# Routing beside the attention jobs, and expert tiles interleaved with the end and the start of attention

### What does this kernel compute?

```python
x = x + encoder(ln(x))     # 4 layers; each: x += mha(ln1(x)), x += ffn(ln2(x)); then a final layernorm
x = x + moe(ln(x))
x = x + rope_attention(ln(x))            # 16 heads of 8, causal
x = x + moe(ln(x))

def moe(x):                              # 8 experts, the same weights both times
    xh = project_to_ball(x @ Wp + bp)
    dist = arccosh(1 + 2 * |xh - c|**2 / ((1 - |xh|**2) * (1 - |c|**2) + EPS))
    top_v, top_i = top_k(-dist, 2)
    w = softmax(top_v)
    return sum over the two picks e of  w_e * (gelu(x @ W1[e] + b1[e]) @ W2[e] + b2[e])
```

### What was edited?

The two groups of a layer have six and two streams, with 31 and 15 tiles. Every engine's program is put together by one function, `order`: the encoder's iterations up to the last job's last chunk; then `tiles_order`, which interleaves the 46 tiles of both groups with the remaining 80 positions of the attention phase (its tail) and, in the first layer, 17 positions of the rope prologue; then the rope jobs, and the second layer's tiles in the same way. All eight streams are routed at fixed positions of the attention iterations: in the first layer stream m two iterations after encoder job 24 + m began, so that six are routed beside encoder jobs and two beside tiles. VectorE's routing chain is cut into several steps at positions of their own. The multiplication, the addition and the residual addition of the final layernorm go from VectorE to GpSimd. The tiles' up-projection has two banks in place of four; the routing matmuls have banks of their own. Four combines lie between the tiles; the other four lie in the rope jobs or, in the second layer, after the last tile.

```diff
-GROUPS = 2
-GS = JOBS // GROUPS
+STREAMS = (6, 2)
+GROUPS = len(STREAMS)
 TILE = 256
-CAP = GS * T
-TILES = (2 * CAP + E * (TILE - 1)) // TILE
-SPARE_TILES = TILES - 2 * CAP // TILE
-GROWS = E * CAP + SPARE_TILES * TILE
-STEPS = 15
+CAPS = tuple(n * T for n in STREAMS)
+GTILES = tuple((2 * n + E * (TILE - 1)) // TILE for n in CAPS)
+GROWS = tuple(E * n + (k - 2 * n // TILE) * TILE for n, k in zip(CAPS, GTILES))
+GBASE = (0, GROWS[0])
+ETILES = sum(GTILES)
 WN = 2 * FT * P + FT + D
 DEEP = 6
 CLEAR = N_ALIBI * H * T // D
-CLEARS = -(-GROUPS * GROWS // CLEAR)
+CLEARS = -(-sum(GROWS) // CLEAR)
+TAIL_LEAD, TAIL_RATE = 4, 1.5
+HEAD_LAG = 13
...
-        xload = resid[:].rearrange("p k (t d) -> p k t d", t=TT)
-        xpT, sqT = qk[:, 0, :], qk[:, 1, :]
+        xload = rtmp[:, 0, :].rearrange("p (t d) -> p t d", t=TT)
+        xpT, sqT = xnT2[:], (rtmp[:, 1, :], ap_sb[:, 0:T])
...
-        bankT, bankX = bank[0], bank[1]
-        bankH, bankY = [bank[2:4], bank[4:6]], bank[6:8]
+        bankX, bankH, bankY = bank[0], bank[1:3], bank[3:5]
+        bankT = [bankF, bankR]
...
-                if tail:
-                    tail_steps((i - jobs) * CHUNKS + pos, tail)
-        def tail_steps(n, route):
-            for m in range(GS):
-                k, off = divmod(n - TAIL_START - m * STREAM_GAP, STEP_GAP)
-                if off == 0 and 0 <= k < STEPS:
-                    route(m, k)
-        TAIL_START, STREAM_GAP, STEP_GAP = -50, 18, 2
-        def iterations(eng, base, jobs, job_a, job_b, extras, tail):
...
+        def order(encoder, rope, tile, finish):
+            for n in range(-2 * CHUNKS, ENC * CHUNKS):
+                encoder(n // CHUNKS, n % CHUNKS)
+            tiles_order(0, lambda n: encoder(ENC + n // CHUNKS, n % CHUNKS), tile, finish,
+                        lambda n: rope(-2 + n // CHUNKS, n % CHUNKS))
+            for n in range(-2 * CHUNKS + 2 * GTILES[1] - HEAD_LAG, JOBS * CHUNKS):
+                rope(n // CHUNKS, n % CHUNKS)
+            tiles_order(1, lambda n: rope(JOBS + n // CHUNKS, n % CHUNKS), tile, finish, None)
+        def tiles_order(round_, tail, tile, finish, head):
+            p = 0
+            for h in range(2 * ETILES):
+                while p < min(2 * CHUNKS, TAIL_LEAD + TAIL_RATE * h):
+                    tail(p)
+                    p += 1
+                tile(round_, h // 2, h % 2)
+                q = h - 2 * GTILES[0]
+                if q >= 0:
+                    finish(round_, q)
+                    if head and q >= HEAD_LAG:
+                        head(q - HEAD_LAG)
+            finish(round_, 2 * GTILES[1])
...
+        def group(S):
+            return GROUPS * (S // JOBS) + (S % JOBS >= STREAMS[0])
+        ROUTE = ENC - JOBS
+        COMBINE_FROM, COMBINE_EVERY = (HEAD_LAG - 2, 7), 6
+        COMBINE = {4: (-2, 25), 5: (-2, 35), 6: (-1, 10), 7: (-1, 20)}
+        COMBINE_BESIDE = 4
...
+            def up(round_, i):
+                n = round_ * ETILES + i
+                pe.wait_ge(exT_ready, n + 1)
+                for ft in range(FT):
+                    if n >= 1 and ft % 2 == 0:
+                        pe.wait_ge(egelu_done, FT * (n - 1) + ft + 2)
+                    mm(bankH[ft // 2][:, (ft % 2) * TILE:(ft % 2 + 1) * TILE], W1[i % DEEP][:, ft * P:(ft + 1) * P],
+                       xcols[n % 2], start=True, stop=True).then_inc(eh_ready, 1)
...
                     last = v.tensor_scalar(row, row, rmv[:, t, 0:1], rrstd[:, t:t + 1], ALU.subtract, ALU.mult)
-                ch.link(last)
-                fw = fin_sb[:, 0:D].unsqueeze(1).broadcast_to([P, TT, D])
-                fb = fin_sb[:, D:2 * D].unsqueeze(1).broadcast_to([P, TT, D])
-                ch.link(v.tensor_tensor(rows, rows, fw, ALU.mult))
-                ch.link(v.tensor_tensor(rows, rows, fb, ALU.add))
-                dve.wait_ge(xr_loaded[M % 2], 16 * (M // 2 + 1))
-                ch.link(v.tensor_tensor(rows, rows, xload[:, M % 2, :, :], ALU.add))
-                ch.end()
+                last.then_inc(rfin_step, 1)
...
+                    route = ((route_layernorm, -1, 19), (route_apply, -1, 22), (distances, -1, 30), (distances_2, -1, 32),
+                             (distances_3, -1, 33), (nearest, -1, 34), (nearest_2, -1, 35), (picked, -1, 36),
+                             (places, -1, 38), (weights, -2, 1))
+                    extras += [(lambda b, j, what=what: what(JOBS + j), rel, (pos, 1)) for what, rel, pos in route]
+                    extras += [(lambda b, j, S=S, i=i: combine(S) if j == i + 2 else None, 2, (pos, 1))
+                               for S, (i, pos) in COMBINE.items()]
+                else:
+                    route = ((route_layernorm, 0), (final_apply, 3), (second_layernorm, 7), (route_apply, 10),
+                             (distances, 19), (distances_2, 21), (distances_3, 22), (nearest, 23), (nearest_2, 24),
+                             (picked, 26), (places, 34), (weights, 36))
+                    extras += [(lambda b, j, what=what: what(j - ROUTE) if j >= ROUTE else None, -2, (pos, 1))
+                               for what, pos in route]
+                return lambda i, pos: position(base, i, pos, jobs, maxima, None, extras)
...
+            def finish(round_, q):
+                S, at = divmod(q - COMBINE_FROM[round_], COMBINE_EVERY)
+                if at == 0 and 0 <= S < COMBINE_BESIDE:
+                    combine(round_ * JOBS + S)
+                if round_ == 0 and q == HEAD_LAG - 1:
                     rope_ln()
-                else:
-                    for m in range(GS, JOBS):
-                        combine(JOBS + m)
+                if round_ == 1 and q == 2 * GTILES[1]:
+                    for S in range(JOBS + COMBINE_BESIDE, 2 * JOBS):
+                        combine(S)
...
+            def final_rows(M):
+                rows = xs[:, M * TT:(M + 1) * TT, :]
+                fw = fin_sb[:, 0:D].unsqueeze(1).broadcast_to([P, TT, D])
+                fb = fin_sb[:, D:2 * D].unsqueeze(1).broadcast_to([P, TT, D])
+                pool.wait_ge(rfin_step, 4 * M + 1)
+                g.tensor_tensor(rows, rows, fw, ALU.mult).then_inc(rfin_step, 1)
+                pool.wait_ge(rfin_step, 4 * M + 2)
+                g.tensor_tensor(rows, rows, fb, ALU.add).then_inc(rfin_step, 1)
+                pool.wait_ge(rfin_step, 4 * M + 3)
+                pool.wait_ge(xr_loaded, 16 * (M + 1))
+                g.tensor_tensor(rows, rows, xload, ALU.add).then_inc(rfin_step, 1)
...
+                    route = ((lambda S: route_rsqrt(2 * S), 1), (final_rows, 4), (lambda S: route_rsqrt(2 * S + 1), 8),
+                             (norm_root, 20), (picked_root, 27)) + tuple(
+                                 (lambda S, k=k: scatter(S, k), 35 + k) for k in range(TT))
+                    extras += [(lambda b, j, what=what: what(j - ROUTE) if j >= ROUTE else None, -2, (pos, 1))
+                               for what, pos in route]
                 else:
-                    rsqrt(ln_index(base, 0))
-                    extras += [(lambda b, j: gather(j) if j >= GS else None, 3, (20, 1))]
-                iterations(pool, base, jobs, None, None, extras, lambda m, k: route(1 if rope_job else 0, m, k))
-            def expert_tile(gg, i, half_tile):
+                    route = ((lambda S: route_rsqrt(JOBS + S), -1, 20), (norm_root, -1, 31), (picked_root, -1, 37)) + tuple(
+                        (lambda S, k=k: scatter(S, k), -2, 1 + k) for k in range(TT))
+                    extras += [(lambda b, j, what=what: what(JOBS + j), rel, (pos, 1))
+                               for what, rel, pos in route]
+                    extras += [(clear_alibi, 2, (0, 1))]
+                    extras += [(lambda b, j, S=S, i=i: gather(S) if j == i + 2 else None, 2, (pos - 8, 1))
+                               for S, (i, pos) in COMBINE.items()]
...
+            def load_tile(round_, i):
+                g, slot = i // GTILES[0], i % DEEP
+                at = i - g * GTILES[0]
+                if round_ == 0 and i == 0:
+                    sp.wait_ge(e_packed, 64)
+                if at == 0:
+                    sp.wait_ge(table_ready, GROUPS * round_ + g + 1)
+                    for n in range(2):
+                        sp.wait_ge(x_scattered[n], 16 * TT * (round_ * JOBS + (STREAMS[0], JOBS)[g]))
+                if i >= DEEP:
+                    sp.wait_ge(ey_added, round_ * ETILES + i - DEEP + 1)
+                elif i in (0, 4):
+                    sp.wait_ge(pv_done, QUADS * (ENC + round_ * JOBS) - (1 if i == 0 else 0))
+                e = sp.value_load(table[g][0:1, 0, at:at + 1], min_val=0, max_val=E - 1)
+                r = sp.value_load(table[g][0:1, 1, at:at + 1], min_val=0, max_val=sum(GROWS) - TILE)
+                sp.dma_start(xrows[slot], x_rows[bass.ds(r, TILE), :].rearrange("(h p) d -> p h d", p=P)).then_inc(w_loaded[slot], 16)
```

(155 more changed lines are left out.)

452 lines of the change are left out of this document (175 added, 277 removed).

### Where does the old version spend its time?

How to read it: one execution, slowest core, us unless ns; L and a number is a source line. 1 busy time by engine, 2 the same in 40 slices (tenths; PEclk the granted TensorE clock), 3 DMA queues, 4 the chain that set the end, 5 groups by cost and what they waited for, 6 DMA issues and landing times.

```text
span 3017.7 us, 51445 instructions
## 1 busy us (share of the span) xinstructions
PE 2467.5 (82%) x19022; PEld 1507.0 (50%) x19022; DVE 1908.4 (63%) x5273; ACT 1473.8 (49%) x2646; POOL 1015.4 (34%) x1233
## 2 busy tenths in 40 slices
PE   3789998989989999998999976568958888856883
PEld 2354555545555455554555533467824444425783
DVE  6877776777767777677676755452267877643412
ACT  0356666666566655666566552223404444523341
POOL 5232332323323233232332234234213434342444
PEclk9799999999999999999999986788969999967896
DMA  4253332332322323323221200445622222004473
GB/s 112 67 154 97 91 113 72 96 104 81 115 78 87 114 81 97 94 85 99 72 66 48 73 19 15 126 129 179 186 76 64 78 60 74 23 20 154 140 243 106
DMA packets 158011, 285.51 MB, mean 95 GB/s; under 512 B 22265, under 2 KB 111993, under 8 KB 156025
## 3 DMA queue, kind: packets, MB, share of 16 engines
q1 hardware_dynamic: 149376, 264.25, 28.5%
q0 software_dynamic: 8384, 17.97, 2.1%
HBM read 227.35 MB, written 95.96 MB: 107 GB/s over the span
## 4 chain that ended last, share of the span: by engine, by line
PE 56%; DVE 18%; POOL 8%; ACT 8%; issue 5%; DMA 3%; SPq 2%; POOLq 0%; ACTq 0%; DVEq 0%
PE bank L524 13%; PE bank L496 8%; PE bank L510 7%; DVE mx L1124 5%; PE bank L629 5%; PE bank L647 5%; PE bank L582 4%; PE bank L589 4%; POOL big L1388 3%; ACT big L726 3%; PE bank L498 3%; PE bank L540 1%; PE bank L555 1%; ACT L726 1%; ACT OT L732 1%
## 5 line engine op out<-in xcount | busy, mean ns | idle before, releaser
L726 ACT ACTIVATE big<-bank 128x512 f32<-128x512 f32 x1600 | 932.2, 599 | 963.8 <-PE bank L510 961.1
L1124 DVE TENSOR_REDUCE mx<-bank 128x4 f32<-128x512 f32 x1600 | 1053.8, 684 | 500.0 <-PE bank L498 495.3
L1388 POOL TENSOR_SCALAR_AFFINE_SELECT big<-big 128x768 f32<-128x768 f32 (+1 forms) x640 | 406.5, 660 | 1190.7 <-ACT big L726 1190.6
L496 PE MATMUL bank<-KS,QS 96*128 96x512 bf16 (+3 forms) x2560 | 700.9, 314 | 88.6 <-DMA KS<-part_scr 50.7
L510 PE MATMUL bank<-QS,KS 99*128 99x512 bf16 (+3 forms) x2560 | 630.3, 309 | 88.2 <-ACT big L726 84.9
L524 PE MATMUL bank<-big,V 128*9 128x512 f32 (+3 forms) x5120 | 472.2, 466 | 53.0 <-POOL big L1388 46.2
L496 PEld LDWEIGHTS bank<-KS,QS 96*128 96x128 bf16 x2560 | 256.4, 100 | 503.4 <-DVE mx L1124 235.8
L498 PE MATMUL bank<-mask_a,ident_b 128*128 128x128 bf16 x2560 | 499.6, 227 | 0.0
L510 PEld LDWEIGHTS bank<-QS,KS 99*128 99x128 bf16 x2560 | 217.2, 100 | 221.3 <-ACT big L726 146.6
L498 PEld LDWEIGHTS bank<-mask_a,ident_b 128*128 128x128 bf16 x2560 | 260.4, 102 | 64.4 <-issue 37.6
L784 ACT ACTIVATE big<-bank,big 128x256 f32<-128x256 f32 x368 | 151.5, 471 | 253.0 <-PE bank L647 252.9
(11 more groups left out here) (208 smaller groups left out, 2730.6 us busy)
## 6 DMA issues: line engine op xcount, KB each, us to landing
big<-e_pack SPq DMA_DIRECT2D x92, 578.0 KB, 4.6
QS<-part_scr SPq DMA_DIRECT2D x480, 96.0 KB
KS<-part_scr SPq DMA_DIRECT2D x480, 96.0 KB
part_scr<-parts SPq DMA_DIRECT2D x80, 384.0 KB, 2.5
x_rows<-in_alibi SPq DMA_DIRECT2D x47, 384.0 KB, 5.1
y_rows<-in_alibi SPq DMA_DIRECT2D x47, 384.0 KB, 5.6
big<-x_rows SPq DMA_DIRECT2D x92, 128.0 KB, 2.5
y_rows<-big SPq DMA_DIRECT2D x92, 128.0 KB, 2.8
```

The lines of the kernel that those rows point to most:

```text
L496: mm(bk[:, col:col + w], Q[0:ROW_MAX, hh, t * P:(t + 1) * P], K[0:ROW_MAX, hh, 0:w], start=True, stop=False)
L726: A(dst, src, ACT.Exp).then_inc(exp_done, 1)
L1124: v.tensor_reduce(dst, src, axis=AX.X, op=ALU.max).then_inc(a_used, 1)
L1388: g.affine_select(out=blocks, in_=blocks, compare_op=ALU.is_ge, fill=0.0, base=0, pattern=[[0, n], [1, P]], channel_multiplier=-1).then_in ...
```

### How fast was the old version?

| | before |
|---|---|
| median of 3 runs | 3020.53 us (3012.97 to 3024.63) |
| the profiled execution's own time | 3019.48 us |
| its span | 3017.7 us |
| PE busy | 2467.5 us (82%) |
| PE weight loads busy | 1507.0 us (50%) |
| DVE busy | 1908.4 us (63%) |
| ACT busy | 1473.8 us (49%) |
| POOL busy | 1015.4 us (34%) |
| mean granted TensorE clock | 0.909 of full speed |

### What happened to the run time?

New time over old: 0.9692, so faster.

The changed kernel takes 2925.44 us (median of 4 runs, 2923.56 to 2926.33); the kernel before, in the same series, 3017.7 us (4 runs, 3012.97 to 3024.63). The ratio is 0.9692, 95% interval 0.967 to 0.9713: 92 us saved, where 108 to 112 had been forecast; the time lies in the stated range.

The account below looks back on a forecast made before the run. TensorE sets the attention jobs' pace, VectorE close behind; nothing is full between attention and tiles. Savings 70 + 15 + 55 + 37 less prices 30 + 35 give 112 us, so about 2910 us, range 2850 to 2970.

Parts of the forecast that it names:

- the price of routing beside the encoder jobs: Six encoder jobs: routing adds 5 us each, 30 us in all, as VectorE's work of 38 us a job gets to 50.
- its way to a slower kernel: Routing's waits delay VectorE's maxima, 16 us on some 14 jobs; tiles no faster: 224 lost, at most 200 saved, 3045 us; slower 0.06.
- The credit for the last encoder job: Last encoder job, slowed by routing before: 48 exponentials took 100 us where the steady encoder's rate gives 63, so 37 saved.
- The price in the rope jobs: About six rope jobs: routing adds 6 us each, 35 us in all, as VectorE's work of 41 us a job gets to 52.
- The hidden prologue: Rope prologue, first layer: 17 of its 80 positions run between tiles, saving 15 of its 68 us.
- The terms for the tiles: Last exponential to last tile: first layer 320 us becomes 250, 70 saved; second layer about 287 becomes 232, 55 saved.
- The allowance of 40 us for gaps and a low clock: Both tile stages: 40 us added to 172 us of tiles and the tail's TensorE work, about 36 us first layer, 20 second.
- the gathers after the last tile stay: End of the kernel: the gathers after the last tile remain, with no saving counted.

### Why was the prediction right, and which of its terms were wrong?

**The direction and the total were right.** The forecast was 2910 us, 2850 to 2970; measured were 2925.4 us, 92 us or 3.1% less than before. The main cause is that TensorE stands idle far less around the expert tiles. The stages from the last exponential to the last tile went from 326.0 to 233.0 us and from 288.6 to 197.7 us, 184 us together. Two things make them up. With the whole attention tail put back ahead of the tiles, and all else as changed, the kernel took 2992.35 us and these stages 272.1 and 218.2 us: 60 us of the 184 are the overlap. The other 124 us are there without the overlap. The traces put about 110 of them between the first tile and the last, which lie 244 us apart in layer 1 and 220 in layer 2 before, and 184 and 169 us with the tail put back. Before, the first 23 tiles of layer 1 came 6.6 us apart, while the second group was routed between them and TensorE waited 33 us for VectorE's routing steps; then no tile ended for 17 us, and the last 23 came 3.6 us apart. With the tail put back, no stream is routed between tiles, and the first 36 come 3.7 us apart. So routing that no longer lies between the tiles is the likely cause of most of the 124 us; no run changed it alone. The Trainium skill, "Perfetto Trace Analysis", section Optimization Strategy, says that a kernel with regimes bound by different engines may gain by interleaving them. By that rule the 60 us are what the interleaving of tail and tiles gives here, and the trace agrees: from the last exponential to the last tile of the second layer the granted clock is 0.97, with the tail put back it is 0.92, with 0.64 in the tail by itself.

**The step that failed: the price of routing beside the encoder jobs.** The prediction put it at 5 us a job, 30 in all, from VectorE's added busy time, and credited 37 us for the last encoder job, which routing had slowed before: a gain of 7 us. Measured, the encoder ended 80.9 us later. The last six encoder jobs took 425 us in place of 349, and a routed one 71 on the mean against 54 for an unrouted one, so the price is about 17 us a job. The added work was forecast well: VectorE is busy 174 us of 240, or 52 us a job, where 50 had been forecast. But it is only 73% busy, and GpSimd 44%, so busy time could not show the price. What the term lacked is the waiting in the engines' orders. GpSimd issues eight scatters 1.26 us apart, and the causal masking behind them starts late, and with it the product with V; with seven of eight scatters left out the encoder ended 37.5 us earlier. That is from the fastest of four executions; by the medians the whole kernel gained 34 to 36 us. With part of VectorE's routing chain left out (about 5.3 us a stream) the encoder ended 15 us earlier, and with both left out 46.6 us earlier. So a little over half of the 81 us is shown to lie in these two; the rest was not isolated. Some of it, and some of what these runs gave back, is the clock: it was 0.89 in the routed jobs, 0.97 in the steady encoder and 0.96 with the scatters left out, and the mean matmul took 130, 120 and 121 ns; at 0.89 that is an estimated 4 us a job. The prediction had named the waits in VectorE's order as its way to a slower kernel, at 16 us a job, and had not counted them. The size was about right for the encoder, but it did not look at GpSimd's order at all, and the kernel was not slower for it because the tiles, which that path took to run no faster, gave 184 us.

**The credit for the last encoder job was read too high.** The 37 us came from 48 exponentials in 100 us, 1760 to 1860 us, but the last of them ends at 1849.7 us, so 10 of the 100 us lie behind it and are counted again in the stage that follows. The last job took 80 us where others took 54, so 26 us were there to gain. Of these 16 came back: after the change the last job still takes 64 us.

**The price in the rope jobs was right in size.** Forecast were 35 us, less 15 for the hidden prologue, so 20; the stage grew by 21.5 us. Here VectorE's chain is what counts, as the prediction had it: with part of it left out the stage fell from 526.0 to 498.9 us, and with seven of eight scatters left out it did not move (525.2). One wait went with it, TensorE's for the last step of VectorE's selection, 16.7 us in 250; the granted clock of that stretch rose from 0.89 to 0.99. How much is VectorE's busy time and how much this wait was not told apart.

**The hidden prologue gave nothing that can be measured.** Forecast were 15 us saved by 17 positions of the rope prologue that run between tiles. With none of the prologue between the tiles the kernel took 2928.76 us, which is not told apart from 2925.44. The interleaved positions shortened the rope stage by 15 us, as forecast (with it the rope jobs' own price is 21.5 + 15, so 36), and the tiles' stage was 11.5 us longer for it.

**The terms for the tiles were too small, and the end was left out.** Forecast were 70 and 55 us for the two stages of tiles; measured were 93.0 and 90.9. The allowance of 40 us for gaps and a low clock was too large in the second layer: the stage of 197.7 us has TensorE busy for 187, at clock 0.97. The prediction said that the gathers after the last tile stay, but that end shrank from 48.9 to 36.3 us: 24 of them are left after it where there were 32. Two of the last four streams belong to the group whose tiles are done early, and the eight gathers of one of them are out before the last tile. These misses, 23 + 36 + 13 = 72 us in favour of the change, stand against 88 in the encoder and 1.5 in the rope stage. That misses this large nearly cancel, 72 against 89, is luck; the total is nearer than its terms, and the range held because of it.

### What carries over to other kernels?

Work moved beside a busy phase is priced by the queues that it joins, not by the idle share of its engines: look on every engine, GpSimd's too, for the instruction of the main path that stands behind it, here masking behind eight scatters, and try to spread a burst so that each piece fits between two such instructions (no run here tried it). Interleaving a phase of short dependent steps with one that keeps TensorE full gains idle time of the first: here 60 us, where TensorE was idle for about 45 of 86 us in one tail and 23 of 50 in the other. Keep such steps out of the full phase where their waits stop it: the tiles came 6.6 us apart with routing between them and 3.7 without. Where the places are already paid for in order, as with 17 positions of the prologue, count what the host phase loses as well.

### What did the runs show of the hardware?

An indirect DMA of 128 rows of 512 bytes holds GpSimd's queue for about 1.25 us (0.95 us busy and 0.30 us to the next), for scatters and gathers alike; eight of them are 10 us in which nothing else of GpSimd's starts.

The 128x512 additions and multiplications of two inputs in the final layernorm take 1.30 us on GpSimd and took 0.69 us on VectorE in the kernel before, a factor of 1.9. (Put back on VectorE in the changed kernel they took 0.69, 1.04 and 0.74 us.) The Trainium skill, "GPSIMD Engine Reference", section Engine selection, puts elementwise work on two inputs at about twice VectorE's time on GpSimd, and this trace agrees. Moving three of them a stream to GpSimd made no difference to the whole that can be measured.
